# The opening of an attention and mixture-of-experts kernel: another order of loads and copies, and the products of probabilities and values as three fp32r matmuls in place of one fp32 matmul

### Which function is being tuned?

```python
q = x + braak_embed[stages][..., None]
attn = softmax(einsum('bsd,btd->bst', q, key), axis=-1)
x = x + einsum('bst,btd->bsd', attn, key)            # values = key, B=8, S=D=256
h = x
g = einsum('bsd,edf->ebsf', h, Wg)                   # E=8 experts, F=1024
u = einsum('bsd,edf->ebsf', h, Wu)
expert_outs = einsum('ebsf,efd->ebsd', silu(g) * u, Wd)
shared = einsum('bsf,fd->bsd', silu(h @ Sg) * (h @ Su), Sd)
out = x + (1 - sg) * einsum('be,ebsd->bsd', gating, expert_outs) + sg * shared
```

### What does the change do?

The value matmul of a batch used to read `kn[b]` and `probsT` in fp32. Now ScalarE rounds both to fp32r, GpSimd makes the rest of the values (`kn_lo`), VectorE that of the probabilities (`probsT_lo`), and three fp32r matmuls replace each fp32 one. There is one buffer of each, so the rounding waits for the value product of the batch before. The loads of the bias rows of batches 2 to 7 move from GpSimd's queue into SyncE's, each behind its batch's x and key. A batch is transposed one batch ahead instead of two. The table of the Silu function is loaded by a small activation ahead of the first half slot. The value products of the last two batches are cut in two pieces. In slot 2 the block sums of the second half of x move from GpSimd to VectorE, and the rounding of that half moves to slots 0 and 1. Rests of x for the first half are made partly in the loop over batches.

```diff
+            kn_hi, kn_lo = (attention_only.enter_context(nc.sbuf_tensor(n, [P, ST, D], F32R)) for n in ("kn_hi", "kn_lo"))
+            probsT_hi, probsT_lo = (... [P, ST, S], F32R ...)
@@ sync
-            for b in range(B):
+            load_rows(xn[0][:, :, :], x, 0, x_loaded[0])
+            load_rows(kn[0][:, :, :], key, 0, k_loaded[0])
+            load_rows(xn[1][:, :, :], x, 1, x_loaded[1])
+            sp.wait_ge(stage_loaded, 16)
+            load_bias(sp, 0).then_inc(bias_loaded[0], 16)
+            load_rows(kn[1][:, :, :], key, 1, k_loaded[1])
+            load_bias(sp, 1).then_inc(bias_loaded[1], 16)
+            for b in range(2, B):
                 load_rows(xn[b][:, :, :], x, b, x_loaded[b])
                 load_rows(kn[b][:, :, :], key, b, k_loaded[b])
-                if b == 1: ...
+                load_bias(sp, b).then_inc(bias_loaded[b], 16)
@@ tensor
-                pe.wait_ge(probsT_copied, b + 1)
+                if 0 in ds:
+                    pe.wait_ge(kn_low, b + 1)
+                    pe.wait_ge(probsT_low, b + 1)
...
+                for d in ds:
+                    for i, (w, a) in enumerate(((kn_hi, probsT_lo), (kn_hi, probsT_hi), (kn_lo, probsT_hi))):
+                        for k in range(ST):
+                            last = pe.matmul(attn_ps[:, d * S:(d + 1) * S], w[:, k, d * P:(d + 1) * P],
+                                             a[:, k, :], start=(i == 0 and k == 0), stop=(i == 2 and k == ST - 1))
...
             scores(0)
-            transpose_xk(2)
             for b in range(1, B - 1):
                 scores(b)
                 transpose_probs(b - 1)
-                if b + 2 < B:
-                    transpose_xk(b + 2)
+                transpose_xk(b + 1)
                 attend(b - 1)
...
             def beside_first_g(k):
                 if k == 1:
-                    attend(B - 2)
+                    attend(B - 2, (0,))
                 if k == 3:
+                    attend(B - 2, (1,))
                     transpose_probs(B - 1)
             def beside_first_u(k):
                 if k == 1:
-                    attend(B - 1)
+                    attend(B - 1, (0,))
+                if k == 3:
+                    attend(B - 1, (1,))
@@ scalar
+            def kn_round(b):
+                act.wait_ge(k_loaded[b], 16)
+                if b:
+                    act.wait_ge(attn_done, b)
+                act.copy(kn_hi[:, :, :], kn[b][:, :, :]).then_inc(kn_high, 1)
...
+                copy_xk(b + 1)
                 exponentials(b)
+                kn_round(b)
...
             exponentials(B - 1)
+            act.activation(table_probe[:, :], ident[:, 0:1], ACT.Silu)
@@ slot of scalar
                 if first and i == 2:
-                    x_high(1, (B11, B21, B22))
+                    x_sums_high(1, 0)
...
+                if first and i < 2:
+                    x_high(1, ((B11, B21), (B22,))[i])
@@ vector
+            def probs_low(b):
+                dve.wait_ge(probsT_copied, b + 1)
+                dve.tensor_tensor(probsT_lo[:, :, :], probsT_ps[:, :].rearrange("p (k s) -> p k s", k=ST),
+                                  probsT_hi[:, :, :].bitcast(F32), ALU.subtract).then_inc(probsT_low, 1)
...
+                if first and i == 2:
+                    dve.wait_ge(w_ready, FP)
+                    x_sums(dve, 1)
...
+                if first and i == 2:
+                    x_low(1, (B11, B21, B22), 3)
                 hidden(0, t, pa[:, :], p2_done, t * 2 + 2)
...
                 maxima(b)
+                probs_low(b - 1)
                 queries(b + 1)
                 normalise(b)
                 residual(b - 1)
-            x_low(0)
+                if b == 5:
+                    x_low(0, (B11, B21), 2)
+            x_low(0, (B22,), 3)
+            x_sums_low(0, 0)
             maxima(B - 1)
-            x_sums_low(0, 0)
+            probs_low(B - 2)
             x_sums_low(0, 1)
             normalise(B - 1)
+            sum_22(0, 0, g_tile(1))
             residual(B - 2)
-            sum_22(0, 0, g_tile(1))
             sum_21(0, 0, g_tile(3))
-            residual(B - 1)
+            probs_low(B - 1)
             hidden(0, 0, pa[:, :], p2_done, 2)
             sum_22(0, 1, u_sum[0])
+            residual(B - 1)
@@ gpsimd
-            pool.wait_ge(stage_loaded, 16)
-            for b in range(2, B):
-                load_bias(pool, b).then_inc(bias_loaded, 16)
+            pool.wait_ge(k_loaded[3], 16)
...
+            def kn_rest(b):
+                pool.wait_ge(kn_high, b + 1)
+                pool.tensor_tensor(kn_lo[:, :, :], kn[b][:, :, :], kn_hi[:, :, :].bitcast(F32), ALU.subtract).then_inc(kn_low, 1)
+            for b in range(4):
+                kn_rest(b)
             w_sums(pool, 0)
             w_low(pool, 0, 0)
+            kn_rest(4)
             w_sums_low(pool, 0, 0)
             pool.wait_ge(x1_ready, 4)
+            kn_rest(5)
             x_sums(pool, 0)
+            kn_rest(6)
             w_sums(pool, 1)
+            kn_rest(7)
```

More of the change, by code:

```diff
@@ L62, in build @@
             kn = [early(f"kn{i}", [P, ST, D]) for i in range(B)]
-            probsT = early("probsT", [P, ST, S])
+            kn_hi, kn_lo = (attention_only.enter_context(nc.sbuf_tensor(n, [P, ST, D], F32R)) for n in ("kn_hi", "kn_lo"))
+            probsT_hi, probsT_lo = (attention_only.enter_context(nc.sbuf_tensor(n, [P, ST, S], F32R))
+                                    for n in ("probsT_hi", "probsT_lo"))
             kT = [early(f"kT{i}", [P, DT, S]) for i in range(4)]
@@ L71, in build @@
         h_hi = [sb(f"h_hi{i}", [P, BLK], F32R) for i in range(4)]
+        h_lo = [sb(f"h_lo{i}", [P, BLK], F32R) for i in range(4)]
         xb0_hi = sb("xb0_hi", [P, 7, BLK], F32R)
@@ L82, in build @@
         gate4 = sb("gate4", [P, 4, BLK])
-        h_lo = [sb(f"h_lo{i}", [P, BLK], F32R) for i in range(4)]
         sums = sb("sums", [P, 4, BLK])
@@ L122, in build @@
         stage_loaded = sem("stage_loaded")
-        first_bias_loaded = [sem(f"first_bias_loaded{i}") for i in range(2)]
-        bias_loaded = sem("bias_loaded")
+        bias_loaded = [sem(f"bias_loaded{i}") for i in range(B)]
         x_loaded = [sem(f"x_loaded{i}") for i in range(B)]
@@ L141, in build @@
         probsT_copied = sem("probsT_copied")
+        probsT_low = sem("probsT_low")
+        kn_high = sem("kn_high")
+        kn_low = sem("kn_low")
         attn_done = sem("attn_done")
@@ L333, in transpose_probs, with attend @@
                 last.then_inc(probsT_done, 1)
-            def attend(b):
-                pe.wait_ge(probsT_copied, b + 1)
[L338 to L344, removed]
+            def attend(b, ds=(0, 1)):
+                if 0 in ds:
+                    pe.wait_ge(kn_low, b + 1)
+                    pe.wait_ge(probsT_low, b + 1)
+                    if b:
+                        pe.wait_ge(x1_ready, b)
+                for d in ds:
[3 more added lines that the diff above has]
+                                             a[:, k, :], start=(i == 0 and k == 0), stop=(i == 2 and k == ST - 1))
+                if DT - 1 in ds:
+                    last.then_inc(attn_done, 1)
             def product(ps, left, right, p, m, gu, begin):
@@ L526, in copy_probsT @@
                 act.wait_ge(probsT_done, b + 1)
-                act.copy(probsT[:, :, :], probsT_ps[:, :].rearrange("p (k s) -> p k s", k=ST)).then_inc(probsT_copied, 1)
+                if b:
+                    act.wait_ge(attn_done, b)
+                act.copy(probsT_hi[:, :, :], probsT_ps[:, :].rearrange("p (k s) -> p k s", k=ST)).then_inc(probsT_copied, 1)
             def x_high(m, rights):
+                act.wait_ge(x1_ready, (m + 1) * B // 2 if B11 not in rights or m else 2)
                 for r in rights:
@@ L615, in slot @@
                 if first and i == 2:
-                    x_high(1, (B11, B21, B22))
+                    x_sums_high(1, 0)
                 copy_q(t, 1)
-                if first and i == 2:
-                    x_sums_high(1, 0)
                 high(0, t)
-                copy_v(t, 1)
                 if first and i == 2:
                     x_sums_high(1, 1)
+                copy_v(t, 1)
+                if first and i < 2:
+                    x_high(1, ((B11, B21), (B22,))[i])
                 high(1, t)
@@ L629, in _ @@
             exponentials(0)
-            copy_xk(2)
+            kn_round(0)
             for b in range(1, B - 1):
                 copy_probsT(b - 1)
-                if b + 2 < B:
-                    copy_xk(b + 2)
+                copy_xk(b + 1)
                 exponentials(b)
+                kn_round(b)
                 if b == 3:
@@ L640, in _ @@
                 if b == 4:
-                    act.wait_ge(x1_ready, 2)
                     x_high(0, (B11, B21))
                 if b == 5:
-                    act.wait_ge(x1_ready, 4)
                     x_high(0, (B22,))
@@ L656, in _ @@
             w_high(1, 1, 0)
+            kn_round(B - 1)
```

(21 more changed lines are left out.)

### Where does the old version spend its time?

One profiled execution on the slowest core, in us unless ns is written; L12 is line 12 of the kernel. 1 busy time (PEld: TensorE's weight loads), 2 busy tenths in 40 slices (PEclk: granted clock), 3 DMA queues, 4 the chain that ended last, 5 costly groups with the idle time before them and its releaser, 6 DMA issues.

```text
span 1148.3 us, 15842 instructions
## 1 busy us (share of the span) xinstructions
PE 1131.4 (99%) x5028; PEld 934.2 (81%) x5028; DVE 613.5 (53%) x888; ACT 701.4 (61%) x1193; POOL 539.3 (47%) x463
## 2 busy tenths in 40 slices
PE   8899999999999999999999999999999999999998
PEld 7777788888888888888888888888888888888886
DVE  3755555554664556445545565455455555466434
ACT  4566576656665667566655666566656665666554
POOL 3566354535453445345534544354435453545333
PEclk9999999999999999999999999999999999999999
DMA  7010010101010010001000100010100010001001
GB/s 212 29 55 1 28 29 28 56 1 29 28 55 0 12 43 27 27 0 55 27 27 0 55 27 27 0 32 22 55 0 27 27 55 0 27 28 28 1 19 56
DMA packets 56158, 36.05 MB, mean 31 GB/s; under 512 B 3442, under 2 KB 55922, under 8 KB 56130
## 3 DMA queue, kind: packets, MB, share of 16 engines
q1 hardware_dynamic: 55776, 34.88, 10.3%
q0 software_dynamic: 352, 0.82, 0.4%
q10 hardware_dynamic: 2, 0.00, 0.0%
HBM read 33.59 MB, written 2.10 MB: 31 GB/s over the span
## 4 chain that ended last, share of the span: by engine, by line
PE 96%; DVE 1%; DMA 1%; ACT 1%; issue 1%; SPq 0%; ACTq 0%; DVEq 0%
PE bank L349 59%; PE bank L370 34%; PE bank L342 1%; DMA kn<-in_fside_BxSxS 1%; PE bank L323 1%; DVE xb_lo L717 0%; SPq L249 0%; DVE acc L763 0%; PE bank L331 0%; PE bank L415 0%; DVE probs L704 0%; PE bank L313 0%; DVE xb_lo L723 0%; DVE gate L750 0%; PE bank L305 0%
## 5 line engine op out<-in xcount | busy, mean ns | idle before, releaser
L858 POOL TENSOR_TENSOR h_lo<-gate,h_hi 128x512 fp32r<-128x512 f32 x288 | 408.9, 1441 | 559.2 <-ACT h_hi L586 559.2
L349 PE MATMUL bank<-xb_lo,uw_hi 128*128 128x512 f32 x1008 | 394.0, 391 | 6.3 <-ACT sums L574 1.9
L349 PE MATMUL bank<-xb_hi,uw_lo 128*128 128x512 f32 x1008 | 392.7, 390 | 0.0
L349 PE MATMUL bank<-xb_hi,uw_hi 128*128 128x512 f32 x1008 | 392.6, 389 | 0.0
L586 ACT CAST h_hi<-gate 128x512 fp32r<-128x512 f32 x288 | 178.4, 622 | 238.0 <-DVE gate L750 235.3
L349 PEld LDWEIGHTS bank<-xb_lo,uw_hi 128*128 128x128 f32 x1008 | 189.3, 188 | 49.5 <-issue 2.6
L370 PE MATMUL bank<-h_hi,dw_hi 128*128 128x512 f32 x576 | 224.5, 390 | 0.0
L370 PE MATMUL bank<-h_hi,dw_lo 128*128 128x512 f32 x576 | 224.1, 389 | 0.0
L349 PEld LDWEIGHTS bank<-xb_hi,uw_lo 128*128 128x128 f32 x1008 | 189.3, 188 | 39.5
L349 PEld LDWEIGHTS bank<-xb_hi,uw_hi 128*128 128x128 f32 x1008 | 189.4, 188 | 38.8
L370 PE MATMUL bank<-h_lo,dw_hi 128*128 128x512 f32 x576 | 177.3, 389 | 0.0
(11 more groups left out here) (74 smaller groups left out, 746.7 us busy)
## 6 DMA issues: line engine op xcount, KB each, us to landing
w_raw<-in_L_cond_Wg SPq DMA_DIRECT2D x64, 128.0 KB, 2.2
w_raw<-in_L_cond_Wu SPq DMA_DIRECT2D x64, 128.0 KB, 2.4
d_raw<-in_L_cond_Wd SPq DMA_DIRECT2D x32, 256.0 KB, 3.1
xn<-in_x SPq DMA_DIRECT2D x8, 256.0 KB, 7.7
kn<-in_fside_BxSxS SPq DMA_DIRECT2D x8, 256.0 KB, 8.3
w_raw<-in_L_cond_Sg SPq DMA_DIRECT2D x8, 128.0 KB, 2.3
w_raw<-in_L_cond_Su SPq DMA_DIRECT2D x8, 128.0 KB, 2.5
d_raw<-in_L_cond_Sd SPq DMA_DIRECT2D x4, 256.0 KB, 3.2
```

What stands on the lines that cost most here:

```text
L349: last = pe.matmul(ps[:, :], w[p][:, left, gu, :], a[m][:, right, :], start=(begin and k == 0), stop=(k == 2), skip_group_check=True)
L858: pool.tensor_tensor(h_lo[tile][:, :], g_tile(tile), h_hi[tile][:, :].bitcast(F32), ALU.subtract).then_inc(lo_done, 1)
```

### What were the times without the change?

| what | before |
|---|---|
| median of three runs | 1149.08 us |
| profiled execution: time, span | 1150.01 us, 1148.3 us |
| PE busy | 1131.4 us (99%) |
| DVE, ACT, POOL busy | 613.5 us, 701.4 us, 539.3 us |
| HBM traffic over the span | 31 GB/s |
| granted TensorE clock, mean over the span | 0.999 |
| four transposes of 128x128, in the chain | 0.44 us |
| ScalarE's copy of a batch's 128x512 from PSUM | 0.59 us |
| VectorE's sum of a batch's 128x512 with PSUM | 0.69 us |

### What happened to the run time?

The kernel now needs 1.1% more time.

The changed kernel took 1161.24 us (median of 4 runs, 1160.15 to 1164.26) against 1148.83 us before: ratio 1.011, 95% interval 1.0086 to 1.0133. The profiled execution took 1164.26 us, the longest of the four and 3.0 us over their median; its span is 1162.5 us against 1148.3 us. All of this difference of 14.2 us lies ahead of the first half slot of the experts, which begins at 64.28 us and before began at 49.70 us. From there to the end of the span it is 1098.2 us after and 1098.6 us before.

The account below looks back on a forecast made before the run. TensorE was taken as busy without a break from about 120 us, so only the earlier hand-over from the opening counts: 4 - 1.5 + 4 + 1.5 = 8 us less, so 1141 us, between 1137 and 1146.

Parts of the forecast that it names:

- first value product: Opening: with bias rows behind their batches, it starts at about 14 us instead of 18.09 us, 4 us sooner.
- The loop keeps its pace: Batches: 4.8 us each holds; extra rounding and rests may cost 1 or 2 us; counted as 1.5 us in the sum.
- The matmuls save: Each value product: twelve fp32r matmuls take 1.4 us against 1.80 us for four fp32 ones, 0.4 us less.
- the wait for copy and rest: Each value product: copy 0.59 us and VectorE's rest 0.69 us, hidden by only 0.88 us of transposes: some 0.4 us waiting.
- extra roundings and rests in batches 3 to 6: Loop over batches: this added work may cost the loop 1 or 2 us.
- The clock: Hand-over: TensorE ran at granted clock 0.66 for 5 us; most goes away, within the hand-over's 4 us.
- The hand-over: Rests made in the loop and the early table load remove most of the waits, about 4 us together with the clock.
- The early load of the Silu table: Hand-over: TensorE sat behind a 1.28 us table load; loading early helps take most away, within the 4 us.
- Slot 2: The 1.9 us wait behind VectorE should go, since roundings and sums are spread out: 1.5 us.
- The way to the other side: GpSimd's and VectorE's rests slow each other, 1.5 us more per batch, experts start late: about 1152 us; slower chance 0.03.

### Why was the prediction wrong?

**The main cause.** The forecast was 8 us less, 1141 us, and the kernel took 12.4 us more, 1161.24 us. Each product of probabilities and values (a value product) now needs a rest of the values that GpSimd makes, and GpSimd's line of work holds other things ahead of it or behind it that TensorE then waits for. With those rests left out (the rounded values taken in their place), and every other engine's work and order as changed, the kernel took 1148.1 us: 13.1 us less, the whole loss. Issuing the loads of the gates at once and putting off GpSimd's wait for them alone gave back 5.7 us, moving the block sums of the first weights ahead of its fourth rest alone 3.9 us, both together 10.4 us (1150.9 us). The Trainium skill, in PSUM — Partial Sum Buffer, section Engine vs sequencer instructions, says that the queues of ScalarE, VectorE and GpSimd are strictly first in, first out. The trace agrees: the first rest of the values waited behind loads of 36 KB that landed at 19.44 us, though its own operand had been rounded at 12.7 us.

**Where the sum went wrong.** In the profiled executions, 14.2 us apart, the first value product was to start 4 us sooner and started 3.5 us later (21.43 us against 17.93 us). From it to the first half slot of the experts it took 42.85 us against 31.77 us: 11.1 us more, where 1.5 us more was forecast for the loop, and the 1.9 us wait at its end was to go. From there to the end it took 0.4 us less.

**The first value product, forecast at 14 us, started at 21.43 us.** This is the step that failed first. The estimate came from the loads and the softmax, and the time was as thought: the rest of the probabilities was there at 14.9 us (14.20 + 0.69). The forecast never followed GpSimd's program from its top, where it waits for batch 3's key and for the gates' loads before its first rest. With fp32 value products in the new order the first one starts at 13.97 us, against 17.93 us before: the 4 us were there. But the forecast put them down to the loads alone and misread the one that was waited for. It was the key of batch 3, counted from 0, issued fourth at 6.90 us and landed at 17.39 us, and not that of batch 2, which TensorE had transposed at 12.63 us. The kernel before transposes batch 3 ahead of its first value product, the changed one only batch 2. That key also landed sooner in the new order, before 12.7 us with fp32 value products. How the 4 us divide between loads and transposes no run shows.

**"The loop keeps its pace" and loses 1 or 2 us.** It lost more, in two ways besides the waits further on. First, a batch in the regular beat takes 5.29 us with three matmuls, not 4.83 us. The matmuls save only 0.13 us of the chain (1.67 us for twelve against 1.80 us), where 0.4 us was forecast, and the wait for copy and rest is 0.57 us, where 0.4 us was. With VectorE's rest left out, on top of both moves on GpSimd, such a batch takes 4.56 us: the wait and what it breaks up cost 0.7 us, and the three matmuls bring 0.3 us. Second, there is the hole of 4.28 us ahead of the fourth product. The forecast allowed for extra roundings and rests in batches 3 to 6, but not for a rounding of weights on ScalarE that waits 3.00 us for GpSimd's block sums, which now stood behind the rest of the fourth batch's values.

**The clock.** The forecast counted on getting back the low granted clock at the hand-over. In the changed kernel the clock fell to about 0.5 in two more places, each after TensorE had stood idle for 4.3 to 7 us: 2.9 us on the product and the scores after the second hole, and 1.3 us on the product after the first (2.93 against 1.67 us). At the hand-over itself it was 0.50 from 67.8 to 72 us, where before it was 0.66 over 5 us: nothing was given back.

**The hand-over, forecast to bring 4 us.** The 1.9 us that TensorE waited there for rests of x became 2.8 us. From the first half slot to the end the changed kernel took 1098.2 us and the kernel before 1098.6 us: almost nothing. With both of GpSimd's holds out of the way (the kernel of 1150.9 us) it is 1096.3 us, 2.3 us better, and with fp32 value products 1095.3 us. But the half slot also begins later behind the batches. In the kernel with both holds removed it is 14.5 us from the fifth value product (37.97 us) to the half slot (52.48 us), against 11.9 us before (37.78 to 49.70 us), and VectorE is busy without a break from 40.25 us on there. The early load of the Silu table did not leave the chain either; it moved from ahead of the first Silu to ahead of a copy that TensorE waits for (1.28 us at 65.81 us, then the copy).

**Slot 2.** A gain of 1.5 us was forecast from spreading the roundings and sums; TensorE's wait behind VectorE there fell from 1.9 to 0.6 us, 1.3 us. With the short waits for ScalarE around it (0.54 us before, 0.15 and 0.58 us after) TensorE gained 1.0 us. The kind of gain was as forecast, its size somewhat smaller.

**The way to the other side.** It named GpSimd's rests and VectorE's slowing each other, at 1152 us. That is the smaller part: 5.8 us remain of the split's cost once both holds are gone. Leaving out VectorE's rest took 3.3 us off, and the changed kernel without GpSimd's rests is 2.8 us under the kernel of 1150.9 us, each uncertain by 1 to 2 us. The larger part, 10.4 us, is a plain wait behind other work in one line, with the low clock that follows it, which it did not name.

**What the order is worth.** With one fp32 matmul per product and everything else as changed the kernel took 1145.07 us, ratio 0.997 (0.9959 to 0.998) to the kernel before: 3.3 us faster. The order was worth less than half of the forecast gain, and the split cost 16.2 us as placed.

### What carries over to other kernels?

When a change gives an engine a new piece of work that the critical engine waits for, read that engine's program from its top: every wait ahead of the new piece, and every piece now behind it, can come onto the path, however small (waiting there for a key and then for 36 KB of gates cost 5.7 us here). A split of an fp32 matmul into three fp32r ones has to be priced with its roundings and rests in a row: here twelve matmuls saved 0.13 us and waited 0.57 us. The row is hidden only as far as TensorE has other work between the transposes of the probabilities and their product, here 0.88 us of transposes. Not tried here were more work in that gap and a second buffer for the rounded values and their rest.

### What did the runs show of the hardware?

VectorE's instructions with operands in SBUF alone took about two and a half to three and a half times as long while GpSimd worked. From VectorE's timeline after:

```profile
50.39 0.68 DVE L710 TENSOR_TENSOR qT<-acc,gate 128x512 f32<-128x512 f32 x1
...
55.76 0.67 DVE L736 TENSOR_TENSOR probsT_lo<-bank,probsT_hi 128x512 fp32r<-128x512 f32 x1
56.36 1.79 DVE L710 TENSOR_TENSOR qT<-acc,gate 128x512 f32<-128x512 f32 x1
58.08 0.15 DVE L722 RECIPROCAL row_inv<-row_sum 128x1 f32<-128x1 f32 x1
58.26 1.17 DVE L724 TENSOR_SCALAR probs<-probs,row_inv 128x256 f32<-128x256 f32 x1
```

From 54.66 us to 60.6 us GpSimd made block sums of x almost without a pause. The sum into qT took 1.79 us in that stretch and 0.68 us outside of it, the scaling of the probabilities 1.17 us against 0.35 us. The rest of the probabilities, which reads one operand from PSUM, took 0.67 us there and 0.69 us elsewhere. The Trainium skill, in GPSIMD Engine Reference, section Key points, says that GpSimd shares its SBUF interfaces with VectorE, with contention for VectorE's instructions that have two SBUF inputs or run in a two-port mode. The row of the sum, with its two SBUF inputs, agrees; whether the scaling ran in such a mode the rows don't show.

In the changed kernel the granted clock fell to the lower level after TensorE had been idle for 7.0 us and for 4.28 us, and stayed there while TensorE was busy again: 6.3 us after the second hole (0.50 and 0.53). It fell once more at the hand-over, after a wait of 2.8 us and a few matmuls. With both holds removed TensorE waited 2.6 and 2.2 us in that stretch, and the clock stayed at 1.00.
